# Order of the first two expert tiles on TensorE in a cross-attention and top-2 mixture kernel

### What is the reference?

```python
x = x + xattn(layernorm(x), ctx, Wq, bq, Wk, bk, Wv, bv)      # x: 2 x 512 x 128, ctx: 2 x 77 x 128
x = x + ffn(layernorm(x), ...)
def ffn(x, gate_w, gate_b, w1, b1, w2, b2):                   # 8 experts, 128 -> 512 -> 128
    scores = softmax(x @ gate_w + gate_b)
    topk_s, topk_i = top_k(scores, 2)
    wf = one-hot(topk_i) weighted with topk_s                 # tokens x 8
    out = zeros_like(x)
    for i in range(8):
        wi = wf[:, i:i + 1]
        h = relu(x * wi @ w1[i] + b1[i])
        y = h @ w2[i] + b2[i]
        out = where(wi > 0, y, out)                           # the chosen expert of highest number stays
    return out
```

### What does the change do?

ScalarE, VectorE and TensorE get another order around tiles 0 and 1. TensorE does the turn of tile 1 right after the first layer of tile 0, then the late slots, the first layer of tile 1, the late scales, the turn of tile 2, and only then the second layer of tile 0. ScalarE copies the turned rows of tile 1 ahead of its ReLUs of tile 0. VectorE's late rows, late goals and ReLUs of tile 1 change places.

```diff
             def step_and_next(j):                       # ScalarE
-                if j == 0:
-
-                    relu_half(0)
-                    copy_xsT(1)
-                elif j + 1 < T:
+                if j + 1 < T:
                     copy_xsT(j + 1)
                     relu_half(j)
...
                 if j == 0:                              # VectorE
                     scale_rows(1)
                     relu_half(0)
+                elif j == 1:
                     late_rows()
-                elif j == 1:
                     scale_rows(2)
+                    relu_half(1)
                     late_goals()
                     dve.wait_ge(xsT_ps, 2)
                     scale_rows(3)
-                    relu_half(1)
                     late_table()
...
                     ins = pe.matmul(y_bank[j % 2][:, 0:D], hT[:, j % 2, c], w2_of(j, e, c), start=c == 0, stop=c == C - 1)
-                    if j == 0 and c == HALF - 1:
-                        turn_x(1)
                 ins.then_inc(y_ps, 1)
 
             def step_and_next(j):                       # TensorE
                 if j == 0:
                     turn_x(0)
                     layer1(0)
+                    turn_x(1)
                     late_slots()
+                elif j == 1:
+                    layer1(1)
+                    late_scales()
+                    turn_x(2)
                     layer2(0)
-                    late_scales()
-                elif j == 1:
-                    turn_x(2)
-                    layer1(1)
                 elif j + 1 < T:
                     layer1(j)
                     turn_x(j + 1)
```

### Where does the old version spend its time?

One profiled execution on the slowest core, in us unless ns is written; L12 is line 12 of the kernel. 1 busy time (PEld: TensorE's weight loads), 2 busy tenths in 40 slices (PEclk: granted clock), 3 DMA queues, 4 the chain that ended last, 5 costly groups with the idle time before them and its releaser, 6 DMA issues.

```text
span 54.3 us, 1508 instructions
## 1 busy us (share of the span) xinstructions
PE 45.9 (85%) x477; PEld 43.4 (80%) x477; DVE 33.9 (62%) x184; ACT 20.2 (37%) x73; POOL 28.0 (52%) x55
## 2 busy tenths in 40 slices
PE   1999979999999997959978999999999999984000
PEld 1999768899999995949948999999999897973000
DVE  0009898446489699797973859996674576372000
ACT  4602446679366101009304363255145154500000
POOL 4700778000005901590966777477777775574720
PEclk9999999999999999999999999999999999999995
DMA  0399359999999969308522212237751221001110
GB/s 0 96 288 211 35 107 411 326 297 357 396 320 294 296 258 381 106 0 236 157 52 52 52 52 64 62 98 239 249 165 52 59 66 51 27 27 45 37 46 18
DMA packets 9290, 8.26 MB, mean 152 GB/s; under 512 B 1428, under 2 KB 7199, under 8 KB 9277
## 3 DMA queue, kind: packets, MB, share of 16 engines
q1 hardware_dynamic: 7784, 6.10, 37.5%
q0 software_dynamic: 608, 1.16, 8.3%
q10 hardware_dynamic: 885, 0.84, 4.5%
HBM read 6.22 MB, written 1.22 MB: 137 GB/s over the span
## 4 chain that ended last, share of the span: by engine, by line
PE 46%; DVE 16%; issue 10%; DVEq 7%; DMA 6%; POOL 4%; SPq 3%; ACT 2%; POOLq 0%; ACTq 0%
PE bank L1005 12%; PE bank L1039 9%; DMA bq_sb<-in_L_xattn_bq 6%; DVEq L210 5%; PE bank L890 4%; PE bank L979 4%; PE bank L931 4%; DVE lo_hot L695 2%; POOL out L370 2%; DVE top_at L646 2%; DVE hT L781 2%; POOL rstd L319 2%; PE bank L996 2%; PE bank L937 2%; PE bank L884 2%
## 5 line engine op out<-in xcount | busy, mean ns | idle before, releaser
L854 PE MATMUL bank<-ones_bf 128*128 128x128 bf16 x164 | 12.1, 239 | 1.2 <-POOL ones_bf L299 1.2
L854 PEld LDWEIGHTS bank<-ones_bf 128*128 128x128 bf16 x164 | 11.2, 109 | 1.2 <-POOL ones_bf L299 1.2
L370 POOL DMA_INDIRECT out<-y_sb,dst_row x10 | 9.9, 989 | 4.5 <-issue 2.4
L1039 PE MATMUL bank<-w_sb,hT 128*128 128x128 f32 (+1 forms) x80 | 10.9, 278 | 0.3
L365 POOL DMA_INDIRECT gat<-token_rows,src_row x9 | 8.9, 988 | 4.2 <-issue 2.1
L1039 PEld LDWEIGHTS bank<-w_sb,hT 128*128 128x128 f32 x80 | 9.8, 191 | 0.7 <-issue 0.7
L319 POOL TENSOR_TENSOR rstd<-varp,half 128x4 f32<-128x4 f32 x4 | 4.1, 1032 | 11.2 <-DVE varp L612 7.6
L781 DVE TENSOR_SCALAR hT<-bank,b1T 128x128 f32<-128x128 f32 x20 | 6.1, 344 | 3.8 <-PE bank L1005 3.1
L1005 PE MATMUL bank<-xsT,w_sb 128*128 128x128 f32 x56 | 7.3, 277 | 0.4 <-ACT xsT L479 0.4
L1005 PEld LDWEIGHTS bank<-xsT,w_sb 128*128 128x128 f32 x56 | 6.8, 192 | 0.5 <-ACT xsT L479 0.5
L485 ACT ACTIVATE hT<-bank,b1T 128x128 f32<-128x128 f32 x20 | 6.3, 367 | 2.4 <-PE bank L1005 1.5
(11 more groups left out here) (154 smaller groups left out, 71.8 us busy)
## 6 DMA issues: line engine op xcount, KB each, us to landing
w_sb<-in_L_ffn_w SPq DMA_DIRECT2D x9, 256.0 KB, 7.4
w_sb<-in_L_ffn_w SPq DMA_DIRECT2D x1, 1024.0 KB, 8.5
w_sb<-in_L_ffn_w SPq DMA_DIRECT2D x1, 768.0 KB, 5.0
w_more<-w_sb SPq DMA_DIRECT2D x3, 256.0 KB, 2.7
token_rows<-rows ACTq DMA_DIRECT2D x2, 276.0 KB, 5.0
x_sb<-in_x SPq DMA_DIRECT2D x2, 256.0 KB, 3.7
b_wide<-in_L_ffn_b SPq DMA_DIRECT2D x1, 512.0 KB, 8.1
out<-y_sb,dst_row POOLq DMA_INDIRECT x10, 2.5
```

What stands on the lines that cost most here:

```text
L370: pool.indirect_dma_start(out_dram, bass.IndirectOffsetOnAxis(dst_row[:, j:j + 1], 0), y_sb[:, j, :], None, bounds_check=N - 1, oob_is_err ...
L854: pe.matmul(to[:, 0:P], ones_bf[:, :], ones_bf[:, :], start=True, stop=True)
L1039: ins = pe.matmul(y_bank[j % 2][:, 0:D], hT[:, j % 2, c], w2_of(j, e, c), start=c == 0, stop=c == C - 1)
```

### How long did it take before?

| what | value |
|---|---|
| time, median of 3 runs | 56.03 us (55.92 to 56.46) |
| the profiled execution's own time | 56.02 us |
| its span in the profile | 54.3 us |
| busy: PE (TensorE matmul) | 45.9 us, 85% |
| busy: DVE (VectorE) | 33.9 us, 62% |
| busy: ACT (ScalarE) | 20.2 us, 37% |
| busy: POOL (GpSimd) | 28.0 us, 52% |
| granted TensorE clock, mean | 0.988 of full speed |
| chain that ended last: PE, DVE | 46%, 16% |

### What was expected?

The prediction took TensorE to bound the kernel where the change acts. It added 0.36 us of new idle time and took off 0.15 us of ReLU waiting: 56.03 + 0.21 = 56.24 us, range 55.9 to 56.6 us.

### Did it help?

New time over old: 1.0057, so slower.

| what | before | with the change |
|---|---|---|
| median, 22 runs each, side by side | 56.37 us | 56.75 us |
| ratio to before, 95% interval | | 1.0057 (1.0032 to 1.0083) |
| profiled execution's own time / its span | 56.02 / 54.3 us | 57.99 / 56.2 us |
| busy PE, DVE, ACT, POOL | 45.9, 33.9, 20.2, 28.0 us | 46.2, 34.0, 20.1, 28.2 us |
| granted clock, mean | 0.988 | 0.979 |

The kernel became 0.57% slower, about 0.32 us (0.0057 of 56.37 us). In 8 of the 22 runs with the change, the profiled one among them, and in 3 of the 22 before, the kernel took over 1 us longer than in the others; the ratio compares the others (medians 56.61 and 56.33 us), and the profiled 57.99 us is not read against 56.02 us.

The account below looks back on a forecast made before the run.

Parts of the forecast that it names:

- TensorE bounds the stretch and any loss in it reaches the end: From tile 0's first layer (28.67 us) to 40.9 us waits stay on TensorE; only idle time there changes the end.
- The gap behind the turn: Between tile 1's turn and first layer, TensorE waits for ScalarE's copy: about 0.36 us idle, added to the path.
- 0.15 us of waiting for tile 0's ReLUs would be won back: Tile 0's second layer no longer waits for its ReLUs; its first half took 0.60 us, its second 0.45 us.
- The order on VectorE, and tile 1's gathered rows: VectorE's moved steps stay several tenths ahead of their readers; tile 1's scaled rows, ready at 29.13 us, precede the turn.
- the loss by a late gather: Tile 1's gathered rows land a microsecond later, holding up the turn by 0.45 us: 56.7 us; slower by over 1%: 0.11.

### Why was the prediction right about the gap and wrong in its sum?

The main cause of the slowdown: with the change, tile 1's first layer stands behind tile 1's turn with only the late slots between them, so TensorE has to wait out ScalarE's copy of the turned rows. From that turn to that layer it takes 0.62 us, where the turn and the late slots took 0.11 + 0.26 = 0.37 us before. That is 0.25 us more, and 0.17 us of it stand in the trace as idle time. The layer then takes 0.11 us more (1.00 instead of 0.89 us from its start to the next), and tile 0's second layer, which no longer stands right behind the late slots, takes 0.08 us less (0.89 instead of 0.97 us). Together that is 0.28 us in the trace, measured from the start of tile 0's first layer to tile 3's turn (4.75 instead of 4.47 us), and 0.32 us (0.18 to 0.47 us by the interval) in the times. Moving the turn half a layer forward took the idle time away and brought the ratio to the kernel before from 1.0057 to 1.0016; two further copies on ScalarE put 0.34 us on the gap and brought the ratio to 1.0113; giving VectorE its old order back left both the gap and the ratio (1.0065).

**That TensorE bounds the stretch and any loss in it reaches the end** was right: tile 3's turn starts 0.26 us later than before (33.40 instead of 33.14 us), and the first layer of tile 6, the last own tile (the forecast called it tile 7's), ends 0.26 us later.

**The gap behind the turn**, forecast at 0.36 us, was there, but was 0.25 us. From turn to first layer it took 30.27 - 29.65 = 0.62 us (0.66 us forecast), and the late slots fill more of it than the 0.18 us that the chain of waits puts down to them: before the change they took 0.26 us from their start to the next, and their weight loads alone run for 0.36 us.

```profile
29.65 0.36 PEld L1008 LDWEIGHTS bank<-hit_token,lo_hot 128*128 128x128 f16 x8
30.27 0.97 PEld L1001 LDWEIGHTS bank<-xsT,w_sb 128*128 128x128 f32 x8 [0.27 <-ACT xsT L479]
...
32.40 0.97 PEld L1001 LDWEIGHTS bank<-xsT,w_sb 128*128 128x128 f32 x8
```

(TensorE's weight loads in the changed kernel; L1008 is the late slots, L1001 the first layer.) What the forecast left out stands in the second line: this load starts at 30.27 us together with its multiply, whereas the load at 32.40 us runs 0.11 us ahead of its multiply at 32.51 us. The layer behind the gap takes 0.11 us longer to the next start than the one at 32.51 us, 1.00 instead of 0.89 us. The Trainium skill ("TensorE: Matmul & The Clock Gate", section "LDWEIGHTS (loading the stationary operand)") gives a load in ns as its columns divided by 1.2, from which 128 columns come to an estimated 107 ns. The 0.11 us by which the load at 32.40 us leads agree with this, though the profile gives a single one of these float32 loads a duration of 0.19 us.

**That 0.15 us of waiting for tile 0's ReLUs would be won back** is the step that failed: tile 0's second layer became 0.08 us shorter, and next to none of that was a wait for ReLUs. The forecast read the 0.15 us from the chain of the kernel before, where the first half of this layer has 0.60 us and the second half 0.45 us. The table by stretches for the kernel before, of 28.5 to 31.4 us, shows what TensorE did there (span of the stretch, then busy time and count of PE (TensorE's multiplies), PEld (its weight loads), DVE, ACT, POOL, then the granted clock, the busy share of the DMA engines and GB/s):

```profile
29.60:30.40 0.80, 0.80 (x15) 0.79 (x14) 0.53 (x3) 0.45 (x2) 0.55 (x1) 1.00 0.21 44
```

TensorE multiplied for 0.80 of these 0.80 us and loaded weights for 0.79. The same stretch with the change:

```profile
29.60:30.40 0.80, 0.63 (x12) 0.52 (x12) 0.55 (x3) 0.45 (x3) 0.56 (x1) 1.00 0.29 72
```

Busy time alone is no proof, since the ends of multiplies are modelled in the profile. The kernel with the turn in the middle of tile 0's first layer is better evidence: there tile 1's first layer follows the late slots without idle time and has no ReLU among its inputs, and yet the late slots take 0.20 us to the next start and the layer 0.11 us more than in mid-stream, 0.31 us together. Before the change the late slots took 0.26 us and the first half of tile 0's second layer 0.07 us more than its second half, 0.33 us together. So at most about 0.02 us was a wait for the ReLUs; the rest goes with the late slots, whose loads (0.36 us) outlast the time to the next start (0.26 us), and the layer behind them pays it: tile 0's second layer before the change, tile 1's first layer with the turn moved forward.

The sum is thus +0.25 + 0.11 - 0.08 = +0.28 us where +0.36 - 0.15 = +0.21 us was forecast. That the two lie so near is in part luck: the gap was taken 0.11 us too long and the layer's 0.11 us left out, which cancel, and what remains is the 0.07 us not won back. With the turn moved forward, the stretch had been expected at 4.32 us, which is 0.15 us under the 4.47 us before, and took 4.61 us, in part for the same reason: tile 1's first layer paid its 0.11 us there as well.

**The order on VectorE, and tile 1's gathered rows** held, as forecast: the scaled rows were done at 28.74 + 0.35 = 29.09 us and the turn started at 29.65 us. So the loss by a late gather did not happen here, and that its 56.7 us lies next to the measured 56.75 us is coincidence.

**The time** of 56.24 us and its range up to 56.6 us missed the measured 56.75 us mostly by the base: three runs had put the kernel before at 56.03 us, and 22 runs beside the changed kernel put it at 56.37 us. That is 0.34 us of the 0.51 us missed; the other 0.17 us are the 0.38 us between the two medians less the 0.21 us forecast. The forecast of no change within 1% held, and 1.0057 times 56.03 us, 56.35 us, would have lain in the range. Three runs that spread by 0.5 us were too few for a base, and the range was too narrow at the top.

Not settled: the last scatter is issued at 50.91 us before and 51.29 us with the change, 0.38 us apart, of which 0.26 us exist at the end of tile 6's first layer. The other 0.12 us arise behind it, among the steps whose expert is looked up at run time: from VectorE's scaled rows at 42.44 us to its ReLUs of tile 7 at 43.41 us it takes 0.97 us before, and 1.09 to 1.10 us in all four other traces: with the change, and with the change and the turn moved forward, VectorE's old order or two further copies. So the 0.12 us seem to go with the new order on TensorE and ScalarE, though there is only one trace of the kernel before; their cause stays open.

### What carries over to other kernels?

When an engine that works through its list without a break hands a result to another engine and needs it back, put enough work of that engine between the two; here 0.62 us of delay needed covering, and the change left 0.44 us (0.10 us to the turn's next start and 0.34 us of late slots) to cover it. Before counting a longer piece of the chain as a wait, look at the busy time of the engine's own rows in that stretch, weight loads included: a piece may be longer because loads are not hidden. And a forecast of a few tenths of a microsecond should be given as a difference to the kernel before; its absolute time is no better than the base.

### What did the runs show of the hardware that was not expected?

- Eight multiplies of 128x8 in float16 take TensorE 0.26 us to the start of the next layer and cost that layer another 0.07 us (0.52 us for a half instead of 0.45 us) in the kernel before: about 0.33 us for which the chain of waits shows 0.18 us. With the turn moved forward it is 0.20 us and 0.11 us. Their weight loads take 0.36 us.
- A float32 layer of eight multiplies takes 0.89 us when its first load runs under the work before it, and 1.00 us when TensorE has just waited, or has just done the late slots. The Trainium skill ("TensorE: Matmul & The Clock Gate", section "Architectural detail: the array is 16× 32×32, not 1× 128×128") says that TensorE can pull weight loads ahead of multiplies in flight; the trace agrees where multiplies are in flight (load at 32.40 us, multiply at 32.51 us), and behind the wait load and multiply both start at 30.27 us.
- Copies of 128x128 on ScalarE last 0.27 us each, but a further one in a row puts off what follows by only 0.17 us (two of them, 0.34 us).
